# One f32 product for three bf16 products of an edge block's queries, and ScalarE's index list moved to the front of a pair of groups

## The chip, the cores and the metric

The kernel runs on one core of a Trainium2 chip. The metric is the device time of one execution in microseconds; smaller is better. A run's time is the median of several executions. One further execution was profiled, and all rows below come from it. Short names: PE is TensorE, PEld its weight loads, DVE is VectorE, ACT is ScalarE, POOL is GpSimd, SP is SyncE.

## What is computed

The program chains four graph layers over 3125 nodes of 128 features and 103125 edges that are sorted by their target node: an attention layer, two rounds of weighted neighbour sums, three GATv2 layers, and a graph convolution. Only the first layer is touched. What matters of it is this:

```python
Q = (x @ Wq + bq).reshape(n, HEADS, DK)      # 8 heads of 16
K = (x @ Wk + bk).reshape(n, HEADS, DK)
V = (x @ Wv + bv).reshape(n, HEADS, DK)
scores = jnp.sum(Q[tgt] * K[src], axis=-1) / math.sqrt(DK)
...
agg = jax.ops.segment_sum(messages, tgt, num_segments=n).reshape(n, HID)
```

The later neighbour sums need a weighted adjacency matrix, which the same loop builds from `src`, `dst` and `edge_weight`.

## The kernel before

Edges are handled in steps of 128, four steps being a group (512 edges) and two groups a pair; there are 208 groups, 104 pairs. All edges of a step have their targets in one block of 128 nodes. A sweep ahead of the loop (`FirstQueries`, seven groups of four node blocks) computes q, k and v with f32 products. It stores k and v as rows of a table in memory, and splits q into three bf16 tiles `q_part` whose sum is q: `split_steps` copies the leading part to bf16 on ScalarE, subtracts it on VectorE, and does so again. Each engine does its part of the sweep in the order of the steps, all seven groups of one step ahead of the next step.

The loop is `dot_scores_and_adjacency`, written out for eight groups (a turn) and repeated 26 times. Every engine has its own instruction stream and waits on counters of the others. For each group n:

- POOL gathers 4 x 128 rows of k and v by source node (L932) into a ring of eight groups, `rows`. The lists of indices come from ScalarE's `index_ring`, made for a pair at a time, four groups ahead (`ask`, L1242).
- ACT turns the targets of the next group into a one-hot matrix: `off` (L1248) and `hot_t` (L1250), 128 x 512. It copies the group's three finished pairs of adjacency sums from PSUM to `stage` (L1290), issues the DMA that keeps the gathered v (L1258) and one that fetches targets for a later group (L1254). At the front of a pair it reads a table into registers (L1273), waits until a line of `stage` is free (`room`) and until the scores of the group three back are done (`zed`), and makes the index list.
- PE gives each edge its target's q by a product with `hot_t`, three bf16 products for each of the four steps that are summed in PSUM (L1354). It then does the adjacency: three times a small product with zeros that opens sums (L1366) and two f32 products of 128 x 200 (L1369). At the front of a pair its queue loads two register tables (L1346, L919). An f32 product shows as two weight loads and two matmuls in the profile.
- DVE makes the one-hot matrices of the adjacency two groups ahead (L1307, L1313), multiplies the products with the gathered k (`z`, L1326) and reduces to scores (`logits`, L1329).
- SP stores finished adjacency lines.

Of the kernel before, what the change touches and what calls it, by code (L numbers as in the profile page):

```python
# [22 lines left out]
ALU = mybir.AluOpType  # L23
# [4 lines left out]
P = 128  # L28
# [332 lines left out]
        out=grp(dst, g), in0=grp(src, g), scalar=SLOPE, in1=grp(src, g), op0=ALU.mult, op1=ALU.max))  # L361


def split_steps(name, parts, src, after):


    def first(j):
        return lambda eng, g: eng.activation(grp(parts[j], g), grp(src, g), ACT.Copy)

    def rest(j, dst):  # L370
        return lambda eng, g: eng.tensor_tensor(grp(dst, g), grp(src, g), grp(parts[j], g), ALU.subtract)
    return [(name + "0", "scalar", after, first(0)), (name + "r0", "vector", [name + "0"], rest(0, src)),
            (name + "1", "scalar", [name + "r0"], first(1)), (name + "r1", "vector", [name + "1"], rest(1, parts[2]))]


def layernorm_steps(B, name, dst, src, after, gamma=None, beta=None):

    st, mv, rs = B.ln_stats, B.ln_mean_var, B.ln_rstd
# [252 lines left out]
class FirstQueries:  # L631


    def __init__(self, B, parts_ctx, ctx):
        w = {n: B.ins["L0_gnn_" + n] for n in ("Wq", "Wk", "Wv", "bq", "bk", "bv")}
        self.table = B.dram("kv", [NODES_PAD, 2 * D])
        self.parts = [B.sb(parts_ctx, f"q_part{j}", [P, GROUPS * WIDE], BF16, side="right") for j in range(3)]
        q, k_, v_, xt = (B.sb(ctx, n, [P, GROUPS * WIDE], side="right") for n in ("q", "k", "v", "xt"))
        wt = {n: B.sb(ctx, n, [P, D], side="right") for n in w}
        self.loads = Loads(B, [(wt[n][:, :], w[n] if n[0] == "W" else rows_of(w[n], D)) for n in w])  # L640
        steps = transpose_steps(B, "xt", B.x, xt, [])
        before = "xt"
        for dst, c in ((q, "q"), (k_, "k"), (v_, "v")):
            steps.append(matmul_step(c + "mm", B, [(xt, wt["W" + c][:, :])], [before]))
            steps.append(add_row_step(c, dst, B.ps, wt["b" + c], ALU.add, [c + "mm"]))
            before = c
            if c == "q":
                steps += split_steps("qs", self.parts, q, ["q"])
        steps += [store_step("store_k", self.table, 0, k_, ["k"]), store_step("store_v", self.table, D, v_, ["v"])]
        self.sweeps = Sweeps(B, steps)  # L650

# [523 lines left out]
            c.advance(16 * A_COLS)  # L1175


def dot_scores_and_adjacency(B, A, table, heads, query_parts, logits, loads):


    nc = B.nc
# [3 lines left out]
    with ExitStack() as ctx:  # L1185
        rows = B.sb(ctx, "rows", [P, RING_STEPS * width])
        local = B.sb(ctx, "local_ring", [P, LOCALS, WIDE], BF16)
        off = B.sb(ctx, "off", [P, 2, WIDE], BF16)
        hot_t = B.sb(ctx, "hot_t", [P, 2, WIDE], BF16)
        z = B.sb(ctx, "z", [P, 2, WIDE])  # L1190
        lo = B.sb(ctx, "lo_hot", [P, A_HOTS, A_GROUP, P])
        at = B.sb(ctx, "at_hot", [P, A_HOTS, A_GROUP, SPAN])
# [16 lines left out]
        with nc.Block() as block:  # L1209
# [29 lines left out]
            @block.scalar  # L1239
            def _(eng):  # L1240
                def ask(n, q):
                    eng.activation(B.index_ring[:, q * GROUP:(q + 2) * GROUP],  # L1242
                                   B.edge_src[:, bass.ds(n * GROUP, 2 * GROUP)], ACT.Copy).then_inc(index.sem, 1)

                def make_hot_t(n, slot, ring, landed_at):
                    eng.wait_ge(asked.sem, asked.at(1) + n)
                    eng.wait_ge(local_in[ring].sem, landed_at)
                    eng.activation(off[:, slot, :], local[:, ring, :], ACT.Square, bias=B.part[:, 1:2]).then_inc(off_made.sem, 1)  # L1248
                    eng.wait_ge(off_made.sem, off_made.at(1) + n)
                    eng.activation(hot_t[:, slot, :], off[:, slot, :], ACT.Relu, bias=B.part[:, 2:3], scale=-1.0  # L1250
                                   ).then_inc(hot_made.sem, 1)

                def fetch(n, slot):
                    eng.dma_start(local[:, slot, :], bass.AP(tensor=B.local_rows.tensor, offset=n * WIDE,  # L1254
                                                             ap=[[0, P], [1, WIDE]])).then_inc(local_in[slot].sem, 16)

                def keep(n, q):
                    eng.dma_start(over_groups(B.spool[bass.ds(n * P, P), :]), group_rows(q, D)).then_inc(kept[q].sem, 16)  # L1258

                pairs = RING_GROUPS // 2  # L1260
                regs = [[eng.alloc_register(f"evac{B.fresh()}") for j in range(A_TURN // 4)] for h in range(pairs)]
                need = eng.alloc_register(f"need{B.fresh()}")
                for n in range(3):
                    fetch(n, n)
                for q in range(0, AHEAD, 2):
                    ask(q, q)
                make_hot_t(0, 0, 0, local_in[0].at(16))
                with eng.Fori(0, RING_TURNS) as i:
                    for q in range(RING_GROUPS):
                        n = i * RING_GROUPS + q  # L1270
                        if q % 2 == 0:
                            pair = i * (RING_GROUPS // 2) + q // 2
                            eng.load(regs[q // 2], A.evac_table[0:1, bass.ds(pair * (A_TURN // 2), A_TURN // 2)].bitcast(I32))  # L1273
                            twos = [eng.snap(r, donate=True, min_val=0, max_val=(1 << 31) - 1) for r in regs[q // 2]]
                            eng.reg_alu(need, twos[0] // NEED_FIELD, 31, ALU.bitwise_and)
                            eng.wait_ge(room.sem, eng.snap(need, min_val=0, max_val=BLOCKS - 1) + (room.at(0) + 1))
                            eng.wait_ge(zed.sem, zed.at((AHEAD + 2) * 2) + n * 2)
                            ask(n + AHEAD, (q + AHEAD) % RING_GROUPS)
                        eng.wait_ge(off_made.sem, off_made.at(1) + n)
                        fetch(n + 3, (q + 3) % LOCALS)  # L1280
                        ring = (q + 1) % LOCALS
                        make_hot_t(n + 1, (q + 1) % 2, ring, local_in[ring].at(16 * ((q + 1) // LOCALS + 1))
                                   + i * (16 * RING_GROUPS // LOCALS))
                        for k in range(A_PAIRS):
                            j = (q % 2) * A_PAIRS + k
                            eng.wait_ge(summed.sem, summed.at(A_HOTS * A_PAIRS + k + 1) + n * A_PAIRS)
                            eng.wait_ge(copied.sem, copied.at(A_SLOTS + k - 1) + n * A_PAIRS)
                            write = field(twos[j // 2], 16 * (j % 2), READ_FIELD, A_LINE // (2 * WIN) - 1, 2 * WIN)
                            read = field(twos[j // 2], 16 * (j % 2) + READ_FIELD.bit_length() - 1, 8, A_SLOTS - 1, 512) + A_BANK * 512
                            eng.activation(stage[:, :].rearrange("p (h l) -> p h l", l=A_LINE)[:, :, bass.ds(write, 2 * WIN)]  # L1290
                                           .rearrange("p h (w d) -> p h w d", d=WIN),
                                           B.ps[:, bass.ds(read, 512)].rearrange("p (w r) -> p w r", w=2)[:, :, 0:SPAN]
                                           .rearrange("p w (h d) -> p h w d", d=WIN), ACT.Copy).then_inc(copied.sem, 1)
                        for s in range(q * GROUP, (q + 1) * GROUP):
                            eng.wait_ge(landed[s].sem, landed[s].at(16) + i * 16)
                        keep(n, q)
                for r in sum(regs, []) + [need]:
                    eng.free_register(r)
# [34 lines left out]
            def _(eng):  # L1333
# [7 lines left out]
                with eng.Fori(0, RING_TURNS) as i:  # L1341
                    for q in range(RING_GROUPS):
# [7 lines left out]
                        eng.wait_ge(zed.sem, zed.at((RING_GROUPS - 1) * 2) + n * 2)  # L1350
                        for k in range(GROUP):
                            at_block = blocks.block(fours[q % 2], k) * D
                            for j, part in enumerate(query_parts):
                                ins = eng.matmul(B.ps[:, (q % 2) * 512 + k * D:(q % 2) * 512 + (k + 1) * D],  # L1354
                                                 hot_t[:, q % 2, k * P:(k + 1) * P],
                                                 part[:, bass.ds(at_block, D)],
                                                 start=(j == 0), stop=(j == len(query_parts) - 1))
                        ins.then_inc(asked.sem, 1)
                        eng.wait_ge(hots.sem, hots.at(1) + n)
                        eng.wait_ge(weighed.sem, weighed.at(1) + n)  # L1360
# [1423 lines left out]
def attention_layer(B, queries, parts_ctx, allocate):  # L2784
# [5 lines left out]
    with ExitStack() as ctx:  # L2790
# [9 lines left out]
        with ExitStack() as ectx:  # L2800
            logits = B.sb(ectx, "logits", [P, STEPS * heads])
            with ExitStack() as pctx:
                A = AdjacencySteps(B, pctx)
                lay_out_adjacency(B, A, logits)
                dot_scores_and_adjacency(B, A, queries.table, heads, queries.parts, logits, after_loop)
            parts_ctx.close()
            extra = B.sb(ectx, "extra", [P, STEPS * EXTRA])
            segment_softmax(B, heads, 1.0 / (D // heads) ** 0.5, logits, extra)
# [291 lines left out]
```

## Time and profile before

| | us |
|---|---|
| median of 3 runs (6201.57 to 6212.66) | 6204.62 |
| profiled execution | 6184.01 |
| its span, first to last instruction | 6182.2 |

Of that span, the sweep that `FirstQueries` shares with the fetching of edge tables is the stretch from 55.0 to 94.4 us, the loop that from 197 to 1404 us. Over the whole span PE is busy for 71%, DVE 71%, POOL 59%, ACT 44%. Such shares are averages over stages with different limits; the loop has its own. The page's line PEclk, the clock that TensorE was granted in tenths of full speed, is 7 to 9 in the loop.

### The profile page before, as it was taken

Reading aid. Unit: us, or ns where it says so; the run is one execution under the profiler, and the core shown is the slowest. Engines: PE = TensorE matmul, PEld = TensorE weight load, DVE = VectorE, ACT = ScalarE, POOL = GpSimd, SP = SyncE. Lnnn points to the kernel's source line nnn. Section 1 sums busy time; section 2 is a strip of 40 time slices with the busy share of each in tenths; the row PEclk is TensorE's granted clock in tenths of the full one; section 3 lists DMA queues with packets and bytes.
Section 4 is the critical chain, followed back from the end, with each engine's and each line's share of the span. In section 5 each row is a group of like instructions: output and inputs, shape, how many; then the busy total and the mean of one; then the engine's idle time right before and its main releaser. Section 6 shows DMA issues by size and latency. Waiting matters only on the chain. (4 is left out here: it accounts for less than half of the span.)

```text
span 6182.2 us, 118569 instructions
## 1 busy us (share of the span) xinstructions
PE 4411.1 (71%) x22866; PEld 3555.4 (58%) x22867; DVE 4359.4 (71%) x10841; ACT 2709.1 (44%) x6558; POOL 3636.4 (59%) x3882
## 2 busy tenths in 40 slices
PE   2688887884888895676777657667775677677738
PEld 2566666663666354665666546656664566566634
DVE  6777777776666217777777687777776777777754
ACT  1344554554554100555555525555555355455441
POOL 2766776771331003777777657777774777777720
PEclk7788888897999997766676666776666666666669
DMA  3566676772442772333333233333331333333317
GB/s 81 159 188 185 195 203 184 192 195 81 133 133 85 250 263 66 92 82 91 91 86 88 56 79 92 86 87 91 86 87 46 83 85 81 80 85 83 79 25 260
DMA packets 579054, 725.59 MB, mean 117 GB/s; under 512 B 90091, under 2 KB 424770, under 8 KB 578687
## 3 DMA queue, kind: packets, MB, share of 16 engines
q0 software_dynamic: 123968, 282.81, 19.6%
q1 hardware_dynamic: 304800, 350.53, 19.0%
q10 hardware_dynamic: 149918, 88.82, 5.2%
q14 instruction: 317, 2.59, 0.1%
q8 instruction: 51, 0.84, 0.1%
HBM read 601.07 MB, written 120.75 MB: 117 GB/s over the span
## 5 line engine op out<-in xcount | busy, mean ns | idle before, releaser
L1769 POOL DMA_INDIRECT rows<-scratch_gat,index x2496 | 2516.8, 1008 | 1341.4 <-issue 744.6
L2087 PE MATMUL sums<-xr,hot_t 128*128 x5016 | 1018.6, 368 | 152.9 <-DVE z L2006 112.0
L2142 PE MATMUL sums<-mix,vhot 128*128 128x128 f32 x4992 | 1065.4, 380 | 2.1
L932 POOL DMA_INDIRECT rows<-scratch_kv,index_ring x832 | 843.1, 1013 | 356.8 <-issue 239.5
L2087 PEld LDWEIGHTS sums<-xr,hot_t 128*128 128x128 f32 x5016 | 908.1, 271 | 202.9 <-issue 186.7
L2142 PEld LDWEIGHTS sums<-mix,vhot 128*128 128x128 f32 x4992 | 922.9, 277 | 46.2 <-issue 0.9
L1836 ACT ACTIVATE moved_sums<-sums x624 | 372.7, 597 | 1087.4 <-PE sums L2142 978.3
L2006 DVE TENSOR_TENSOR z<-sums,rows 128x512 f32<-128x512 f32 x624 | 429.0, 688 | 543.5 <-DMA rows<-scratch_gat,index 493.0
L1826 ACT ACTIVATE vhot<-iota,edge_local 128x128 f32<-128x128 f32 x2496 | 789.4, 390 | 0.0
L1369 PE MATMUL sums<-at_hot,lo_hot 128*128 128x200 f32 x2496 | 654.8, 416 | 3.4
L1369 PEld LDWEIGHTS sums<-at_hot,lo_hot 128*128 128x128 f32 x2496 | 499.4, 231 | 61.0 <-issue 25.1
L1992 DVE TENSOR_TENSOR mix<-rows,alpha 128x256 f32<-128x256 f32 x1248 | 472.8, 420 | 62.6 <-PE sums L2142 17.5
L2011 DVE SCALAR_TENSOR_TENSOR z<-z,gat_a 128x256 f32<-128x256 f32 x1248 | 476.0, 423 | 21.4
L1830 ACT ACTIVATE vhot<-vhot,part 128x512 f32<-128x512 f32 x624 | 450.3, 722 | 20.3
L2017 DVE TENSOR_REDUCE logits<-z 128x16 f32<-128x512 f32 (+1 forms) x624 | 428.8, 687 | 40.3
L1354 PE MATMUL sums<-q_part,hot_t 128*128 x2496 | 330.2, 235 | 175.8 <-issue 125.8
L1354 PEld LDWEIGHTS sums<-q_part,hot_t 128*128 128x128 bf16 x2496 | 229.9, 103 | 299.6 <-issue 244.3
L1290 ACT ACTIVATE stage<-sums x624 | 299.8, 499 | 162.4 <-PE sums L1369 129.0
L2138 PE MATMUL sums<-zeros 128*128 128x8 bf16 x624 | 116.4, 187 | 333.0 <-DVE sums L1979 142.8
L1313 DVE TENSOR_SCALAR lo_hot<-iota,adj_lo,adj_w 128x128 f32<-128x128 f32 x1260 | 349.4, 367 | 0.0
L1307 DVE TENSOR_TENSOR at_hot<-adj_iota,adj_at 128x400 f32<-128x400 f32 x630 | 323.8, 569 | 8.6 <-PEq L1335 8.5
L2138 PEld LDWEIGHTS sums<-zeros 128*128 128x128 bf16 x624 | 67.7, 108 | 448.3 <-issue 447.5
(511 smaller groups left out, 6178.5 us busy)
## 6 DMA issues: line engine op xcount, KB each, us to landing
piece<-scratch_adj SPq DMA_DIRECT2D x90, 1280.0 KB, 6.2
local_ring<-scratch_local_rows SPq DMA_DIRECT2D x633, 128.0 KB
scratch_spool<-rows ACTq DMA_DIRECT2D x208, 256.0 KB, 3.2
vals<-scratch_spool SPq DMA_DIRECT2D x208, 256.0 KB, 2.6
scratch_adj<-stage SPq DMA_DIRECT2D x25, 1600.0 KB
rows<-scratch_gat,index POOLq DMA_INDIRECT x2496
local_ring<-scratch_local_rows ACTq DMA_DIRECT2D x211, 128.0 KB
mask<-scratch_masks SPq DMA_DIRECT2D x234, 80.1 KB
```

The lines of the kernel that those rows point to most:

```text
L932: eng.indirect_dma_start(slots[:, s * width:(s + 1) * width], None, table, bass.IndirectOffsetOnAxis(ap=B.index_ring[:, s:s + 1], axis=0)) ...
L1354: ins = eng.matmul(B.ps[:, (q % 2) * 512 + k * D:(q % 2) * 512 + (k + 1) * D], hot_t[:, q % 2, k * P:(k + 1) * P], part[:, bass.ds(at_bloc ...
L1369: ins = eng.matmul(B.ps[:, bass.ds(here, SPAN)], lo[:, q % A_HOTS, k, :], at[:, q % A_HOTS, k, :], start=False, stop=True, skip_group_chec ...
L1769: eng.indirect_dma_start(rows[:, slot, q, k * LINE:(k + 1) * LINE], None, table, bass.IndirectOffsetOnAxis(ap=index[:, slot, s:s + 1], axis=0)
L1826: ins = eng.activation(hot[:, v % MIXES, k * P:(k + 1) * P], B.iota[:, :], ACT.Square, scale=-1.0, bias=B.edge_local[:, bass.ds(m * GROUP ...
L1830: eng.activation(hot[:, v % MIXES, :], hot[:, v % MIXES, :], ACT.Relu, bias=B.part[:, 2:3], scale=-4.0).then_inc(hot_v.sem, 1)
L1992: ins = eng.tensor_tensor(over_groups(mix[:, v % MIXES, :])[:, half, :].rearrange("p k (h d) -> p k h d", h=heads), lined(rows[:, of, v, : ...
L2006: eng.tensor_tensor(over_groups(zz), over_groups(B.bank(ASK_BANK + q % 2)), lined(rows[:, slot, q, :])[:, :, 0:D], ALU.add).then_inc(zed.s ...
L2011: ins = eng.scalar_tensor_tensor(out=half, in0=half, scalar=0.0, in1=a, op0=ALU.max, op1=ALU.mult)
L2017: eng.tensor_reduce(in_portion(lg[:, slot, 0:R], q), zz.rearrange("p (k h d) -> p k h d", k=GROUP, h=heads), X_AXIS, ALU.add).then_inc(red ...
L2087: ins = eng.matmul(B.ps[:, at + k * D:at + (k + 1) * D], hot_t[:, slot, k * P:(k + 1) * P], queries[:, bass.ds(at_block, D)], start=True, ...
L2142: ins = eng.matmul(B.ps[:, bass.ds(of_block * D, D)], hot[:, v % MIXES, k * P:(k + 1) * P], mix[:, v % MIXES, k * D:(k + 1) * D], start=Fa ...
```

## The change

The split of q is dropped; q stays as one f32 tile. `hot_t` becomes f32, and each step of 128 edges gets one f32 product with the block of q. In ScalarE's stream the index list of a pair, with its wait for `zed`, stands ahead of the register load and the wait for `room`.

```diff
-        self.parts = [B.sb(parts_ctx, f"q_part{j}", [P, GROUPS * WIDE], BF16, side="right") for j in range(3)]
-        q, k_, v_, xt = (B.sb(ctx, n, [P, GROUPS * WIDE], side="right") for n in ("q", "k", "v", "xt"))
+        self.q = q = B.sb(parts_ctx, "q", [P, GROUPS * WIDE], side="right")
+        k_, v_, xt = (B.sb(ctx, n, [P, GROUPS * WIDE], side="right") for n in ("k", "v", "xt"))
...
-            if c == "q":
-                steps += split_steps("qs", self.parts, q, ["q"])
...
-        hot_t = B.sb(ctx, "hot_t", [P, 2, WIDE], BF16)
+        hot_t = B.sb(ctx, "hot_t", [P, 2, WIDE])
...
+                            eng.wait_ge(zed.sem, zed.at((AHEAD + 2) * 2) + n * 2)
+                            ask(n + AHEAD, (q + AHEAD) % RING_GROUPS)
                             eng.load(regs[q // 2], A.evac_table[0:1, bass.ds(pair * (A_TURN // 2), A_TURN // 2)].bitcast(I32))
...
                             eng.wait_ge(room.sem, eng.snap(need, min_val=0, max_val=BLOCKS - 1) + (room.at(0) + 1))
-                            eng.wait_ge(zed.sem, zed.at((AHEAD + 2) * 2) + n * 2)
-                            ask(n + AHEAD, (q + AHEAD) % RING_GROUPS)
...
-                            for j, part in enumerate(query_parts):
-                                ins = eng.matmul(B.ps[:, (q % 2) * 512 + k * D:(q % 2) * 512 + (k + 1) * D],
-                                                 hot_t[:, q % 2, k * P:(k + 1) * P],
-                                                 part[:, bass.ds(at_block, D)],
-                                                 start=(j == 0), stop=(j == len(query_parts) - 1))
+                            ins = eng.matmul(B.ps[:, (q % 2) * 512 + k * D:(q % 2) * 512 + (k + 1) * D],
+                                             hot_t[:, q % 2, k * P:(k + 1) * P], queries[:, bass.ds(at_block, D)],
+                                             start=True, stop=True)
```

On PE, the first step's product of an even group, right behind the register tables, stands like this before (ISA rows are register work and waits of the queue; `q_part_23` to `q_part_25` are the three parts):

```order
L1349 REGISTER_ALU
L1350 ISA
L1354 ISA
L1354 MATMUL sums<-q_part_23,hot_t 128x128
L1354 REGISTER_ALU
L1354 MATMUL sums<-q_part_24,hot_t 128x128
L1354 REGISTER_ALU
L1354 MATMUL sums<-q_part_25,hot_t 128x128
```

and like this in the changed kernel, where line numbers are 12 to 15 lower:

```order
L1335 REGISTER_ALU
L1336 ISA
L1339 ISA
L1339 MATMUL sums<-q,hot_t 128x128
L1339 ISA
L1339 MATMUL sums<-q,hot_t 128x128
```

The third MATMUL row of the first fence closes step one there; in the second fence the second one already belongs to step two, and the two register instructions between parts are gone.

On ACT, the front of a pair at the start of a turn stands like this before (the DMA is the fetch of targets):

```order
L1268 ISA
L1273 TENSOR_LOAD adj_evac_table
L1275 REGISTER_ALU x2
L1276 ISA
L1277 ISA
L1242 ISA
L1242 ACTIVATE index_ring<-edge_src 128x8
L1279 REGISTER_ALU
L1254 ISA
L1254 DMA local_ring<-scratch_local_rows 128x512
```

and like this in the changed kernel:

```order
L1254 ISA
L1228 ISA
L1228 ACTIVATE index_ring<-edge_src 128x8
L1261 ISA
L1261 TENSOR_LOAD adj_evac_table
L1263 REGISTER_ALU x2
L1264 ISA
L1265 REGISTER_ALU
L1240 ISA
L1240 DMA local_ring<-scratch_local_rows 128x512
```

The list has moved ahead of the load and of the `room` wait (L1276 before, L1264 now); the fetch stands behind both, as before.

## Rows read from the trace of the kernel before

**Rows 1.** Busy time, granted clock and DMA share by stretch: the sweep, the loop.

```profile
55.00:94.40 39.40, 24.55 (x187) 24.17 (x185) 22.38 (x35) 11.70 (x20) 14.88 (x15) 0.82 0.63 117
...
197.00:1404.00 1207.00, 992.48 (x5616) 786.81 (x5616) 919.61 (x2296) 609.01 (x1146) 841.62 (x831) 0.85 0.69 191
```

Columns: stretch and its length, busy time (and instructions) of PE, PEld, DVE, ACT and POOL, granted clock, DMA share, GB/s.

**Rows 2.** Groups of instructions in the loop: busy, mean ns | idle before and releasers.

```profile
L932 POOL DMA_INDIRECT rows<-scratch_kv,index_ring x831 | 842.1, 1013 | 348.1 <-issue 239.5 <-ACT index_ring L1242 108.5
```

**Rows 3.** Waits in the loop: total us, times, longest us.

```profile
POOL rows L932 <- issue: 239.5, 770, 1.3
DVE z L1326 <- PE sums L1354: 232.1, 167, 5.3
...
POOL rows L932 <- ACT index_ring L1242: 108.5, 61, 3.6
...
ACT index_ring L1242 <- DVE z L1326: 62.7, 27, 3.3
...
DVE z L1326 <- DMA rows<-scratch_kv,index_ring: 11.3, 10, 4.0
```

**Rows 4.** One pair by stage: odd adjacency, idle, even product, even adjacency, odd product.

```profile
799.95:802.69 2.74, 2.69 (x15) 2.17 (x15) 2.59 (x6) 2.18 (x4) 2.13 (x3) 1.00 0.86 194
802.69:804.31 1.62, 0.01 (x1) 0.00 (x1) 1.62 (x7) 0.65 (x2) 1.05 (x2) 1.00 0.65 173
804.31:806.36 2.05, 1.79 (x12) 1.13 (x13) 0.16 (x1) 0.04 (x1) 1.70 (x2) 1.00 0.76 201
806.36:810.32 3.96, 3.95 (x15) 3.51 (x16) 3.73 (x9) 2.51 (x5) 2.58 (x4) 0.59 0.49 132
810.32:811.19 0.87, 0.87 (x14) 0.76 (x13) 0.75 (x3) 0.04 (x1) 0.71 (x1) 0.91 0.53 151
```

**Rows 5.** Register loads in the loop, by line: ns minimum/median/maximum.

```profile
L1346 PEldq TENSOR_LOAD <-adj_pe_table x103: 763/865/3342, 207.6 to 1391.7; - x103
...
L919 PEldq TENSOR_LOAD <-blocks x103: 528/545/2342, 208.7 to 1392.6; - x103
...
L1273 ACTq TENSOR_LOAD <-adj_evac_table x104: 708/1122/3262, 198.4 to 1393.9; - x104
```

**Rows 6.** The adjacency of an early even group, by stretch.

```profile
245.34:250.32 4.98, 4.98 (x17) 4.36 (x18) 4.22 (x11) 2.66 (x5) 3.76 (x5) 0.50 0.57 155
```

**Rows 7.** Two groups of f32 query products in the second layer's loop, by stretch.

```profile
2489.87:2490.85 0.98, 0.97 (x8) 0.97 (x8) 0.95 (x3) 0.98 (x4) 0.95 (x1) 1.00 0.90 303
2497.47:2499.50 2.03, 2.03 (x9) 1.78 (x8) 2.00 (x5) 1.76 (x6) 1.46 (x2) 0.50 0.36 52
```

**Rows 8.** Timeline of ACT in that pair: start us, us, engine, line, operation.

```profile
803.14 0.50 ACT L1290 ACTIVATE stage<-sums  x1 [0.30 <-ACT stage L1290]
803.46 0.56 ACTq L1258 DMA_DIRECT2D scratch_spool<-rows  x1
806.32 0.21 ACT L1242 ACTIVATE index_ring<-edge_src 128x8 int32 x1 [2.68 <-issue]
...
807.85 0.72 ACT L1250 ACTIVATE hot_t<-off,part 128x512 bf16<-128x512 bf16 x1
...
811.15 0.50 ACT L1290 ACTIVATE stage<-sums  x1 [0.89 <-PE sums L1369]
...
813.66 0.72 ACT L1250 ACTIVATE hot_t<-off,part 128x512 bf16<-128x512 bf16 x1
```

**Rows 9.** Groups of instructions in the sweep, columns as in Rows 2.

```profile
L329 PE MATMUL sums<-Wv,xt 128*128 128x128 f32 x56 | 9.4, 349 | 3.8 <-DVE k L339 3.8
...
L371 DVE TENSOR_TENSOR q_part<-q,q_part 128x512 bf16<-128x512 f32 x7 | 4.5, 701 | 0.0
L371 DVE TENSOR_TENSOR q<-q,q_part 128x512 f32<-128x512 f32 x7 | 4.4, 698 | 0.0
```

**Rows 10.** A ScalarE instruction of later layers, columns as in Rows 2.

```profile
L1830 ACT ACTIVATE vhot<-vhot,part 128x512 f32<-128x512 f32 x624 | 450.3, 722 | 20.3
```

**Rows 11.** Timeline of POOL: the loop's last gather.

```profile
1385.44 0.95 POOL L932 DMA_INDIRECT rows<-scratch_kv,index_ring  x1 [0.30 <-issue]
```

More of the change, by code:

```diff
@@ L361, in leaky_step @@
         out=grp(dst, g), in0=grp(src, g), scalar=SLOPE, in1=grp(src, g), op0=ALU.mult, op1=ALU.max))
[L364 to L373, printed above, removed]
 def layernorm_steps(B, name, dst, src, after, gamma=None, beta=None):
@@ L1175, in lay_out_adjacency, with dot_scores_and_adjacency @@
             c.advance(16 * A_COLS)
-def dot_scores_and_adjacency(B, A, table, heads, query_parts, logits, loads):
+def dot_scores_and_adjacency(B, A, table, heads, queries, logits, loads):
     nc = B.nc
@@ L2804, in attention_layer @@
                 lay_out_adjacency(B, A, logits)
-                dot_scores_and_adjacency(B, A, queries.table, heads, queries.parts, logits, after_loop)
+                dot_scores_and_adjacency(B, A, queries.table, heads, queries.q, logits, after_loop)
             parts_ctx.close()
```

## The prediction

> **What bounds the kernel now.** I read the stretches first [rows 1]: the change touches the sweep before the loop (39.4 us) and the first layer's loop (1207.0 us); after 1404 us the programs are the same. The loop runs 104 pairs of groups, 1207.0/104 = 11.6 us each. The loop's lines [rows 2] then give what each engine needs. GpSimd runs 831 recorded gathers (of 832) at 1013 ns, with 0.31 us of issue between two (239.5 us over 770 waits [rows 3]): 1.32 us each, 8 x 1.32 = 10.6 us a pair. VectorE needs 919.6/104 = 8.8 us [rows 1].
>
> The waits [rows 3] show that the gathers, though close to the pace, don't set it. GpSimd waits 108.5 us for index lists, and VectorE waits only 11.3 us for gathered rows against 232.1 us for TensorE's query products. So the products come last.
>
> One pair cut into stages [rows 4] shows why they are late. After an odd group's adjacency TensorE is idle for 1.62 us, in which its queue loads two register tables (0.87 and 0.55 us, medians [rows 5]). Then twelve bf16 products take 2.05 us at a granted clock of 1.00, though the same twelve take 0.87 us in the odd group, where they were queued behind the adjacency. So in the even group the queue sets the pace, not the array. Behind this thin stretch the clock is taken down (0.59), and the adjacency takes 3.96 us where the odd group's took 2.74 us with its drain; a group wholly at 0.50 took 4.98 us [rows 6]. A group's adjacency is the same work each time, so the clock alone costs up to 2.2 us.
>
> **The change part by part.**
>
> *Product at a pair's start.* Twelve products with eight register instructions between them become four f32 products, which the profile will show as eight loads and eight matmuls. The second layer's loop has the same form: from an empty queue the eight loads take 0.98 us at clock 1.00 and 2.03 us at 0.50 with their matmuls [rows 7]. To these 0.98 us I add the 0.2 us that the queue needs to the adjacency's first load (2.05 us less TensorE's busy 1.79 us is 0.26 us now [rows 4]): 1.2 us in place of 2.05 us. That is -0.85 us a pair, -88 us in 104 pairs. Bounds: at 0.50 it is 2.03 + 0.2 = 2.2 us, a loss of 0.2 us; the -88 us hold as long as the clock here stays at 1.00.
>
> *Product in the odd group.* Queued behind the adjacency, 0.87 us become 0.98 us: +0.1 us. Where the queue was empty it gains the same 0.85 us. How the odd groups divide can't be seen in one row, so I take the middle, -0.35 us a pair, -36 us; bounds +11 and -88 us. The Trainium skill ("FP8 and Floating Point Precision", TensorE Precision Notes) says that true FP32 takes four passes through the array; three bf16 products are three, so by this rule alone each group would cost a third more, 0.87 x 4/3 = 1.16 us, 0.29 us more. The rows agree that f32 is slower where the array sets the pace (0.98 against 0.87 us).
>
> *Clock.* The thin stretch before the drop shortens from 1.62 + 2.05 us to 1.62 + 1.2 us, with the array nearly full in the second part. If the low stretch behind it goes, up to 3.96 - 2.4 = 1.5 us a pair come back (2.4: the odd group's 2.74 us less a last matmul's drain of 0.3). The loop's mean of 0.85 [rows 1] says that 30% of it, 362 us, run at 0.50. I count nothing here, as the next limit takes the gain: TensorE's path is 11.6 - 0.85 - 0.35 = 10.4 us a pair without it, already under GpSimd's 10.6.
>
> *Index list first.* ScalarE now makes the list after the register load (median 1.12, maximum 3.26 us [rows 5]), at 806.32 us in the pair shown [rows 8], where the DMA ahead was issued by 804.0. The list would come about 1.1 + 0.5 us earlier. It takes 0.2 us, and the load then stands behind it; fetch, `off` and `hot_t` behind both start when they did, as the sum is the same. Today this is worth nothing, since rows land long before they are read (11.3 us of waits). Once GpSimd sets the pace it removes its 108.5 us of waits. Its danger is the wait ahead of the list: for scores of the third group back. If that held ScalarE, the load could no longer hide in it. The waits [rows 3] put 62.7 us in 27 waits there, so at worst 27 x 1.6 = 43 us; I take 0, because VectorE's wait for products is a group's, not three groups', and what ended last in those 27 can be an earlier update of the same count.
>
> *Split removed.* VectorE's fourteen subtractions (4.5 + 4.4 us) stood between the q and the k sums, and TensorE waited 3.8 us for k [rows 9]. So between 3.8 and 8.9 us go; I take 5, because k's and v's stores and GpSimd's own gathers end in the same block and hide part. `hot_t` in f32 costs ScalarE nothing: its instruction takes 0.72 us in bf16 [rows 8], and one from f32 to f32 of the same 128x512 takes 722 ns [rows 10].
>
> *What holds next.* GpSimd: 832 x 1.32 = 1098 us of gathers, and behind them the last group's landing, scores and store (now the loop ends 17.6 us after the last gather, at 1386.4 [rows 11]; I take 10). That is 1108 us in place of 1207, so at most -99 us. ScalarE: from an odd group's third `stage` copy (803.14) to the list `hot_t` of the next odd group (807.85 + 0.72) 5.4 us, from an even group's third copy (811.15) to the next list (813.66 + 0.72) 3.2 us, and two more copies of 0.5 us in each: 10.6 us [rows 8], in a pair that begins a turn and so has the loop's branch in it. The three engines thus need 10.4 to 10.6 us, and waits between equals cost something. Of TensorE's -88 - 36 = -124 us the loop can take 99; I take -90, 9 us above the floor.
>
> **Sum.** -90 - 5 = -95 us. Against the profiled execution (6184.0 us, span 6182.2) that is 6089 us; the median before is 6204.6, 20.6 above it, so 6110 us. A change under 0.2% (12 us) can't be told from none.
>
> **The rivals.**
>
> 1. *ScalarE's list sets the pace.* The chain odd adjacency, copy, register load, `hot_t`, odd product, odd adjacency closes once a pair: 0.4 + 5.4 + 0.3 + 1.2 + 2.7 = 10.0 us. (The 0.4 is from the adjacency's end at 802.69 [rows 4] to the copy at 803.14 [rows 8]; the 0.3 for ScalarE's hand-over to TensorE is taken from it, a little less.) If a third of the odd groups run at 0.50 (product +1.0, adjacency +2.2), it is 11.1 us, and the loop gains 0.5 x 104 = 52 us: 6204.6 - 57 = 6148 us. For it: ScalarE's long loads. Against: odd groups run at 0.91 to 1.00 in the pair shown.
>
> 2. *Slower: the odd product now waits for `hot_t` on an empty queue, and the clock falls behind it.* Same chain, in most odd groups at 0.50: it passes 11.6 us when half of them do (1.6/3.2). With four in five it is 12.6 us, +100 us: 6300 us. For it: the second layer's f32 loop has stretches at 0.50. Against: the wait is short (10.0 against 10.4 us of TensorE's own work).
>
> 3. *Slower: the array, not the queue, is the limit in both groups.* Per unit of clock the twelve took 0.87 x 0.91 = 0.79 us [rows 4], the f32 eight 0.98 [rows 7]; at the loop's 0.85 that is 0.93 and 1.15 us, so 208 x 0.22 = +46 us, less 5: 6246 us. This is the case in which the Trainium skill's rule on four passes, above, would decide. The 2.05 us at full clock for work of 0.87 speak against it.
>
> 4. *Gathers stretch.* With the DMA at 0.69 already [rows 1], faster issue could slow them: at 1.45 us each (832 x 1.45 = 1206) nothing is gained but the 5 us of the sweep: 6200 us. Single gathers are all near 1.0 us, so this is unlikely.
>
> 5. *Gathers shorten and the clock comes back.* Many gathers take 0.95 us, as the last does [rows 11]: at 0.95 + 0.31 = 1.26 us all would take 1048 us, and ScalarE's chain, 10.0 us a pair, 1040. With 10 us behind, the loop takes 1058: -149 - 5, 6051 us.
>
> **How the numbers follow.** Forecast (-80 to -105 us): 0.60. Rival 1: 0.20, rival 2: 0.04, rival 3: 0.03, rival 4: 0.05, rival 5: 0.08. Both ends of the range: the floor with all of the sweep, -99 - 9 = -108, and 16 us of rival 5's 50, gives 6080; rival 1 with a little more than a third of the odd groups slow, -40 us in all, gives 6165. Faster: forecast, rivals 1 and 5 and a little of 4, 0.89; same 0.04; slower: rivals 2 and 3, 0.07.
>
> **What would show it.** Right: the even group's product near 1.2 us and the odd one's near 1.0; PEclk of the loop over 0.88; GpSimd's wait for index lists under 30 us, and VectorE's wait for gathered rows well over 11.3 us, as the gathers now set the pace; loop near 1117 us, k's sums right behind q's. Wrong: gathers of 1.4 us, odd adjacencies at 0.50, or TensorE waiting for `hot_t` for over 1 us a pair.

## The result

| | before | changed |
|---|---|---|
| median, us (8 runs each, one chip) | 6201.36 (6192.18 to 6212.66) | 6088.68 (6077.86 to 6096.26) |
| ratio, 95% interval | | 0.9817 [0.9805, 0.9829] |
| profiled execution, us | 6184.01 | 6084.34 |

The kernel is 112.7 us faster by its medians and 99.7 us by the two profiled executions. 6110 us was forecast, in 6080 to 6165.

### The profile after

The loop by one stretch, from the first gather to the end of the last copy to `stage` (columns as in [rows 1]):

```profile
189.00:1302.00 1113.00, 838.21 (x4788) 714.12 (x4786) 917.45 (x2301) 593.58 (x1146) 839.09 (x832) 0.92 0.74 208
```

The same bounds before are 195.2 and 1403.6 us: 1208.4 us have become 1112.6, and 6.2 us more went ahead of the loop. VectorE's and GpSimd's busy times are what they were; TensorE is busy for 154 us less, and its clock went from 0.85 to 0.92. Groups of instructions in the loop (columns as in [rows 2]):

```profile
L918 POOL DMA_INDIRECT rows<-scratch_kv,index_ring x832 | 839.1, 1009 | 269.7 <-issue 239.9 <-ACT index_ring L1228 29.8
L1339 PE MATMUL sums<-q,hot_t 128*128 x1664 | 255.8, 300 | 269.1 <-issue 145.7 <-ACT hot_t L1236 112.4 <-DVE logits L1315 6.7
L1236 ACT ACTIVATE hot_t<-off,part 128x512 f32<-128x512 bf16 x209 | 150.8, 722 | 6.8
```

The waits in the loop (total us, times, longest us) answer to [rows 3]:

```profile
POOL rows L918 <- issue: 239.9, 787, 0.3
DVE z L1312 <- PE sums L1339: 139.1, 127, 5.4
PE sums L1339 <- ACT hot_t L1236: 112.4, 96, 3.1
POOL rows L918 <- ACT index_ring L1228: 29.8, 45, 8.7
DVE z L1312 <- DMA rows<-scratch_kv,index_ring: 19.2, 12, 4.4
```

The gathers now run almost without a pause: 787 follow the one before at once. Of the 29.8 us for lists, 8.7 are the wait of the very first, and most of the others are no longer than the 0.3 us that lie between any two gathers: only four pauses exceed 0.4 us, 9.0 us in all, where there were 63 with 113.7 us before. But VectorE still waits for products, not for rows, and the last copy ends 12.5 us after the last gather. Ahead of TensorE's products a wait for `hot_t` of 112.4 us stands, which was 45.5 us (48 times) before.

Three groups of the loop by stage (odd adjacency, idle, even product, even adjacency, idle, odd product), and an even product and its adjacency 10 us earlier; they answer to [rows 4]:

```profile
715.95:718.45 2.50, 2.50 (x17) 2.05 (x14) 2.18 (x4) 1.22 (x3) 1.92 (x2) 1.00 0.69 174
718.45:719.64 1.19, 0.01 (x2) 0.01 (x1) 1.19 (x5) 1.19 (x4) 1.01 (x1) 1.00 0.82 197
719.64:720.73 1.09, 1.09 (x9) 0.97 (x9) 1.00 (x4) 0.49 (x1) 0.79 (x2) 1.00 0.45 131
720.73:723.47 2.74, 2.69 (x16) 2.15 (x15) 2.49 (x5) 0.59 (x2) 2.13 (x3) 1.00 0.96 275
723.47:724.86 1.39, 0.00 (x1) 0.00 (x1) 1.39 (x6) 1.36 (x4) 1.08 (x2) 1.00 1.06 303
724.86:725.94 1.08, 1.08 (x9) 0.97 (x9) 0.54 (x3) 0.96 (x3) 0.78 (x2) 1.00 1.10 354
709.75:710.85 1.10, 1.10 (x9) 0.98 (x9) 0.27 (x2) 0.21 (x1) 0.84 (x1) 1.00 0.72 185
710.85:715.03 4.18, 4.18 (x16) 3.73 (x16) 3.66 (x9) 2.13 (x4) 3.22 (x4) 0.59 0.60 180
```

The even product takes 1.1 us, and TensorE is busy through it. The adjacency behind it takes 2.74 us at a clock of 1.00, but still 4.18 us at 0.59 in the pair before: the low stretches became fewer, they did not go. Of the 104 even adjacencies 59 took over 3.5 us before, at a clock of 0.50 to 0.61, and 29 do so now; of the odd ones 8 and 3.

One pair is not the loop. The table adds the same stages over all 104 pairs, from the starts of the records on TensorE's timeline: product to the first load of the adjacency; from there to the start of its last matmul; from there to the next product (idle, with up to 0.2 to 0.3 us of that matmul). Its last columns belong to experiments below.

| us over the loop | before | changed | one_bf16 | same_three | act_late_again |
|---|---|---|---|---|---|
| even product | 210 | 123 | 92 | 115 | 125 |
| even adjacency | 356 | 296 | 303 | 324 | 305 |
| to the odd product | 48 | 123 | 223 | 108 | 59 |
| odd product | 144 | 104 | 98 | 95 | 99 |
| odd adjacency | 261 | 254 | 386 | 259 | 259 |
| to the even product | 184 | 208 | 112 | 211 | 241 |
| sum | 1203 | 1108 | 1214 | 1112 | 1088 |

So the change took 127 us out of the products and 67 us out of the adjacencies, whose work is unchanged (the clock), and gave 99 us back as idle time ahead of products.

In the sweep (columns as in [rows 9]) v's sums no longer wait for VectorE's k, and TensorE's three products follow each other:

```profile
L329 PE MATMUL sums<-Wv,xt 128*128 128x128 f32 x56 | 6.4, 275 | 0.0
L339 DVE TENSOR_TENSOR q<-sums,bq 128x512 f32<-128x512 f32 x7 | 4.8, 692 | 9.1 <-PE sums L329 9.1
L339 DVE TENSOR_TENSOR k<-sums,bk 128x512 f32<-128x512 f32 x7 | 4.8, 692 | 1.4 <-PE sums L329 1.4
```

### The profile page after: what moved, and what is told of

Its sections match the earlier page's. It is cut to its first block and busy times, and to the rows that moved or that the text cites. A ratio compares the mean times of both kernels' runs of the same rounds, so it can differ in the third digit from the quotient of the medians.

```text
span 6082.5 us, 115291 instructions
## 1 busy us (share of the span) xinstructions
PE 4275.6 (70%) x22034; PEld 3494.8 (57%) x22035; DVE 4348.0 (71%) x10827; ACT 2684.1 (44%) x6544; POOL 3629.9 (60%) x3882
## 5 line engine op out<-in xcount | busy, mean ns | idle before, releaser
L1353 PE MATMUL sums<-at_hot,lo_hot 128*128 128x200 f32 x2496 | 576.0, 379 | 4.2
L1353 PEld LDWEIGHTS sums<-at_hot,lo_hot 128*128 128x128 f32 x2496 | 441.5, 208 | 55.3 <-issue 12.0
L1339 PE MATMUL sums<-q,hot_t 128*128 x1664 | 255.8, 300 | 269.1 <-issue 145.7
L1339 PEld LDWEIGHTS sums<-q,hot_t 128*128 128x128 f32 x1664 | 220.2, 202 | 322.7 <-issue 322.6
L1234 ACT ACTIVATE off<-local_ring,part 128x512 bf16<-128x512 bf16 x209 | 150.9, 722 | 382.7 <-issue 303.4
```

The source lines that it names most:

```text
L1353: ins = eng.matmul(B.ps[:, bass.ds(here, SPAN)], lo[:, q % A_HOTS, k, :], at[:, q % A_HOTS, k, :], start=False, stop=True, skip_group_chec ...
```

## The experiments

Theory A is the forecast: with the products short, the gathers set the pace. Theory B: TensorE's queue and ScalarE's chain still set it. A first set of four kernels takes the change apart; the kernel before, run beside them, has a median of 6194.18 us (19 runs). Times of different sets are compared by their ratio to it.

### f32_only: the list back behind the register load

```diff
-                            eng.wait_ge(zed.sem, zed.at((AHEAD + 2) * 2) + n * 2)
-                            ask(n + AHEAD, (q + AHEAD) % RING_GROUPS)
                             eng.load(regs[q // 2], A.evac_table[...])
...
                             eng.wait_ge(room.sem, ...)
+                            eng.wait_ge(zed.sem, zed.at((AHEAD + 2) * 2) + n * 2)
+                            ask(n + AHEAD, (q + AHEAD) % RING_GROUPS)
```

> The change without its second part: one f32 product per edge block, and the index list back behind the register load and the room wait. Theory A (the gathers set the pace of the loop, as forecast): in the changed kernel GpSimd starts a pair within 2.6 us of the end of its list in 23 of 102 pairs; a list that comes 1.6 us later delays it there, so about +25 us against the changed kernel, 6114 us. Theory B (TensorE's queue and ScalarE's chain still set the pace, and the gathered rows wait some 8 us to be read): the delay is taken from that slack, within 6 us of the changed kernel, 6089 us, with GpSimd's waits for lists up from 30 to over 60 us.

6075.27 us (6070.65 to 6087.58), ratio 0.9818 [0.9795, 0.984]. Its loop and two of its waits:

```profile
188.00:1294.10 1106.10, 838.59 (x4788) 714.95 (x4786) 915.23 (x2301) 594.13 (x1146) 840.60 (x832) 0.92 0.74 209
...
DVE z L1312 <- DMA rows<-scratch_kv,index_ring: 28.2, 18, 5.4
POOL rows L918 <- ACT index_ring L1228: 23.9, 29, 8.4
```

The f32 product alone has the whole gain: theory B's time, not the 6114 us of A. But GpSimd's waits for lists have gone without the new order, where theory B had them rise to over 60 us.

### ask_only: the list first, with three bf16 products and the split

Against the kernel before:

```diff
+                            eng.wait_ge(zed.sem, zed.at((AHEAD + 2) * 2) + n * 2)
+                            ask(n + AHEAD, (q + AHEAD) % RING_GROUPS)
                             eng.load(regs[q // 2], A.evac_table[...])
...
                             eng.wait_ge(room.sem, ...)
-                            eng.wait_ge(zed.sem, zed.at((AHEAD + 2) * 2) + n * 2)
-                            ask(n + AHEAD, (q + AHEAD) % RING_GROUPS)
```

> The kernel before with only the index list moved ahead of the register load; three bf16 products remain. Both theories: nothing in the time, within 10 us of the kernel before (6201 us), since rows land 12 us before they are read there; GpSimd's waits for lists fall from 108 us. If it gains 30 us or more, the order on ScalarE's queue has a worth of its own that neither theory has.

6190.63 us, ratio 0.9995 [0.9981, 1.0008]; the loop, and GpSimd's wait:

```profile
195.20:1414.90 1219.70, 991.52 (x5620) 784.05 (x5618) 918.40 (x2301) 606.79 (x1146) 840.07 (x832) 0.85 0.69 190
...
POOL rows L932 <- ACT index_ring L1242: 126.6, 56, 8.7
...
ACT index_ring L1242 <- DVE z L1326: 0.6, 1, 0.6
```

No difference that this measurement can tell: the list's place alone is worth nothing here. The waits for lists, expected to fall, did not: 117.9 us without the very first, 108.5 before. ScalarE hardly waits for scores ahead of a list here; a list is late because ScalarE's stream comes to its place late.

### keep_split: the changed kernel, with the split still made and not used

```diff
+            if c == "q":
+                steps += split_steps("qs", self.parts, q, ["q"], self.rest)
```

> The changed kernel with the split of q into three bf16 tiles kept in the sweep ahead of the loop; nobody reads the three tiles. The 6 us by which the loop starts earlier in the changed kernel come back if VectorE's fourteen subtractions were their cause: +6 us, 6095 us, loop unchanged at 1113 us. If the stores and the gathers of the sweep set its end, the loop starts as early as in the changed kernel: 6089 us.

6089.07 us, ratio 0.9833 [0.9813, 0.9852]. In its sweep VectorE's subtractions and TensorE's wait for k are back, and the first gather starts at 196.17 us, not at 189.02:

```profile
L329 PE MATMUL sums<-Wv,xt 128*128 128x128 f32 x56 | 8.1, 316 | 3.8 <-DVE k L339 3.8
L371 DVE TENSOR_TENSOR q_part<-q_rest,q_part 128x512 bf16<-128x512 f32 x7 | 4.5, 702 | 0.0
...
196.17 1.31 POOL L934 DMA_INDIRECT rows<-scratch_kv,index_ring  x1 [10.52 <-ACT index_ring L1244]
```

The 6 to 7 us ahead of the loop are those of the split. The total does not show them apart: the intervals of this ratio and the changed kernel's overlap, and the loop, expected unchanged, took 1120.7 us here, 8 us more, for a reason that was not sought.

### one_bf16: one bf16 product in place of the f32 one

```diff
-        self.q = q = B.sb(parts_ctx, "q", [P, GROUPS * WIDE], side="right")
+        self.q = q = B.sb(parts_ctx, "q", [P, GROUPS * WIDE], BF16, side="right")
...
-        hot_t = B.sb(ctx, "hot_t", [P, 2, WIDE])
+        hot_t = B.sb(ctx, "hot_t", [P, 2, WIDE], BF16)
```

This kernel leaves out two of the three parts of q.

> The changed kernel with q and hot_t in bf16 and a single bf16 product per block: two of the three parts of q are left out. The array's work on the product falls to a quarter of the f32 form, the number of instructions that TensorE's queue issues stays. Theory A: the loop is unchanged, within 10 us of 1113 us, total 6089 us. Theory B with the array as its limit: the odd group's product falls from 1.0 to about 0.5 us and the loop gains 30 to 50 us. Theory B with the queue and ScalarE's chain as its limit: even product near 1.1 us, loop within 15 us of the changed kernel's; lower if the granted clock falls with the work taken out (loop clock under 0.85, adjacencies of 4.4 us, loop 20 to 60 us longer).

6183.29 us (10 runs, 6155.16 to 6189.79), ratio 0.9975 [0.9957, 0.9993]: nearly the whole gain is gone. A loop 20 to 60 us longer was named for a lower clock; it is 106 us longer. The loop; then an odd product with its adjacency; then waits in the loop:

```profile
189.60:1408.10 1218.50, 910.38 (x3952) 708.03 (x3952) 922.63 (x2301) 601.06 (x1146) 836.51 (x832) 0.78 0.68 190
...
710.60:711.70 1.10, 0.95 (x4) 0.39 (x5) 0.11 (x1) 0.95 (x3) 0.80 (x2) 0.77 0.61 172
711.70:716.50 4.80, 4.76 (x15) 4.13 (x16) 4.43 (x11) 2.34 (x4) 3.62 (x4) 0.50 0.73 185
...
DVE z L1312 <- PE sums L1339: 247.2, 178, 4.6
PE sums L1339 <- ACT hot_t L1236: 207.9, 99, 3.9
```

The products are still shorter than the f32 ones (92 + 98 us against 123 + 104 in the table), but the granted clock fell to 0.78, TensorE was busy for 910 us in place of 838 with far fewer instructions, and the odd adjacencies, 254 us in the changed kernel, take 386 us: 77 of 104 took over 3.5 us, 3 in the changed kernel. Their sums reach ScalarE later, `hot_t` comes later, and TensorE stands longer ahead of the next product. This is the mechanism of rival 2, in a kernel whose products are shorter than those of the changed one.

A second set of kernels, with 6193.36 us before (7 runs), asked what holds the loop now.

### act_late: ScalarE's register load and its wait for `room` behind `hot_t`

```diff
-                            eng.load(regs[q // 2], A.evac_table[...])
-                            twos = [...]
-                            eng.reg_alu(need, ...)
-                            eng.wait_ge(room.sem, ...)
                         eng.wait_ge(off_made.sem, off_made.at(1) + n)
                         fetch(n + 3, (q + 3) % LOCALS)
...
                         make_hot_t(n + 1, ...)
+                        if q % 2 == 0:
+                            eng.load(regs[q // 2], A.evac_table[...])
...
+                            eng.wait_ge(room.sem, ...)
```

> The changed kernel with ScalarE's register load (and the room wait) moved behind the one-hot list of the next group, ahead of the stage copies that need it: 1.2 to 1.5 us leave the chain from an odd group's third copy to the next odd group's list. Theory A (gathers set the pace): the loop stays at 1106 to 1113 us, total within 8 us of the changed kernel. Theory B (TensorE's queue and ScalarE's chain set the pace): TensorE's 112 us of waits for hot_t fall under 60 us and the loop gains 15 to 40 us, down to GpSimd's 1098 + 10; then VectorE's waits for gathered rows, 19 us now, rise over 60 us.

6078.85 us (6067.53 to 6085.26), ratio 0.9816 [0.9799, 0.9832]. VectorE's waits for rows rose to 154.7 us, as theory B has it; TensorE's waits for `hot_t`, which were to fall under 60 us, are 142.7 us. It was run again beside the changed kernel, and its rows stand there.

### late_loads: TensorE's slot table behind the products as well

```diff
-                            eng.load(regs[q // 2], A.pe_table[...])
-                            slots = [...]
                             fours = blocks.load(q, 2, n)
...
                         ins.then_inc(asked.sem, 1)
+                        if q % 2 == 0:
+                            eng.load(regs[q // 2], A.pe_table[...])
+                            slots = [...]
```

> As the kernel with ScalarE's late register load, and TensorE's slot table (0.87 us, at times over 3 us) loaded behind the query products, where only the adjacency needs it. Theory A: the loop stays at 1106 to 1113 us. Theory B: TensorE's idle time ahead of even products, 2.0 us from the last adjacency product, falls to about 1.2 us; its path is then well under GpSimd's 10.6 us a pair, the gathers become the pace, VectorE's waits for rows rise over 100 us, and the loop ends near 1098 + 10 us, 5 to 10 us under the changed kernel.

6077.5 us (6069.69 to 6084.17), ratio 0.9814 [0.9797, 0.983]; the loop:

```profile
190.50:1288.90 1098.40, 859.20 (x4788) 744.72 (x4786) 909.01 (x2301) 610.99 (x1146) 840.34 (x832) 0.89 0.77 211
...
DVE z L1313 <- DMA rows<-scratch_kv,index_ring: 156.1, 92, 6.1
```

No more than act_late: another 1.3 us in the median.

### same_three: three bf16 products of one and the same tile

```diff
-                            ins = eng.matmul(..., queries[:, bass.ds(at_block, D)], start=True, stop=True)
+                            for j in range(3):
+                                ins = eng.matmul(..., queries[:, bass.ds(at_block, D)], start=True, stop=True)
```

with q and `hot_t` in bf16 as in one_bf16. Two of the three parts of q are left out here too.

> The changed kernel with q and hot_t in bf16 and three bf16 products per block that all read the same tile, so that no register instruction stands between the three; two parts of q are left out. The array gets the work of the kernel before, TensorE's queue nearly that of the changed one. If the thin stretch at a pair's start (register instructions between the products) was what cost time before: even product 1.1 to 1.3 us where the kernel before has 2.0, granted clock of the loop 0.87 or more, loop 1105 to 1150 us. If the f32 form's greater work is needed to hold the clock: clock 0.80 to 0.86, loop 1150 to 1210 us.

One run, 6096.16 us; the loop:

```profile
189.40:1305.80 1116.40, 838.25 (x5620) 684.16 (x5618) 918.08 (x2301) 594.70 (x1146) 839.30 (x832) 0.89 0.75 207
```

Twelve bf16 products a group, as before the change, but one address for three: 4 us from the changed kernel's loop. So what the change removed is the register work between products. And against one_bf16, two more products per step, which add nothing but work for the array, make the loop 102 us shorter, at a clock of 0.89 in place of 0.78 (87 us between the times, 6183.29 and the single 6096.16).

### thin_store: the adjacency's stores cut from 1.6 MB to 64 KB each

```diff
-                    eng.dma_start(B.adj[bass.ds(b * P, P), :].rearrange("p (h d) -> p h d", d=P),
-                                  lines[:, :, bass.ds((b % 2) * P, P)]).then_inc(stored.sem, 16)
+                    eng.dma_start(B.adj[bass.ds(b * P, P), 0:P],
+                                  stage[:, bass.ds((b % 2) * P, P)]).then_inc(stored.sem, 16)
```

> The changed kernel with each of the 25 adjacency stores cut from 1.6 MB to 64 KB inside the loop (the adjacency is filled with x ahead of the loop and is wrong; the fill adds time, so only the loop counts). If these stores are what makes register loads take 3 us and more once a turn: no load over 2 us, and the fifteen stalls of 5 us ahead of even products go. Theory A: the loop still takes 1100 to 1113 us. Theory B: TensorE's path loses 15 x 3.5 = 50 us, until the gathers bind: loop 1098 to 1105 us, VectorE's waits for rows over 60 us.

The rest of the adjacency is filled ahead of the loop with other numbers. One run, 6171.65 us, with some 99 us of that filling, so only the loop compares. The loop, a wait in it, and then the register loads of ScalarE and of TensorE's slot table in this kernel (ns minimum/median/maximum):

```profile
288.40:1388.90 1100.50, 837.62 (x4788) 705.57 (x4786) 913.27 (x2299) 593.06 (x1146) 844.51 (x832) 0.94 0.67 176
...
DVE z L1320 <- DMA rows<-scratch_kv,index_ring: 152.7, 133, 3.2
...
L1269 ACTq TENSOR_LOAD <-adj_evac_table x104: 740/1238/1412, 291.4 to 1380.0; - x104
...
L1340 PEldq TENSOR_LOAD <-adj_pe_table x104: 763/772/1645, 286.6 to 1377.5; - x104
```

and in the changed kernel:

```profile
L1261 ACTq TENSOR_LOAD <-adj_evac_table x104: 711/1244/3258, 191.5 to 1292.9; - x104
...
L1332 PEldq TENSOR_LOAD <-adj_pe_table x104: 763/782/3137, 187.3 to 1290.4; - x104
```

Without the large stores no load of ScalarE is longer than 1.41 us and none of TensorE's longer than 1.65 us, and VectorE waits for rows. The long loads come with the stores: in the changed kernel all sixteen of ScalarE over 2 us begin 1.0 to 6.6 us after the issue of a store. A small store also frees its line of `stage` sooner, but that wait was short already: ScalarE waited 6.8 us for SyncE in the whole changed loop.

### The last runs: which version is fastest, and is the list's place worth anything where the gathers pace

In this set the kernel before has 6197.56 us (8 runs). list_last is act_late with the list moved behind the wait for `room`:

```diff
-                            eng.wait_ge(zed.sem, zed.at((AHEAD + 2) * 2) + n * 2)
-                            ask(n + AHEAD, (q + AHEAD) % RING_GROUPS)
...
                             eng.wait_ge(room.sem, ...)
+                            eng.wait_ge(zed.sem, zed.at((AHEAD + 2) * 2) + n * 2)
+                            ask(n + AHEAD, (q + AHEAD) % RING_GROUPS)
```

> The changed kernel once more, beside the next two. Both theories: 6075 to 6096 us, loop 1107 to 1117 us, VectorE's waits for gathered rows 10 to 30 us.

> ScalarE's register load and the wait for room behind hot_t, once more, now beside the changed kernel on one chip. The theory that the gathers then set the pace alone: loop 1095 to 1101 us, VectorE's waits for gathered rows over 120 us, and a time 8 to 16 us under the changed kernel's. The rival, that TensorE's queue and ScalarE's chain set it as much as before: within 4 us of the changed kernel.

> As the run before, and the index list behind the register load and the wait for room again (the change's second edit undone where the gathers set the pace). If a list made first is worth something once GpSimd paces, as the prediction said: GpSimd waits 60 us or more for lists, loop 1140 to 1200 us, 40 us or more above the run before. The rival, that lists made four groups ahead are in time in either place: GpSimd's waits for lists under 35 us, time within 6 us of the run before.

| 5 runs each | median, us | ratio, 95% interval | span, us |
|---|---|---|---|
| after_again | 6087.99 (6075.97 to 6100.11) | 0.9829 [0.981, 0.9847] | 6074.2 |
| act_late_again | 6075.98 (6065.46 to 6084.18) | 0.981 [0.9794, 0.9826] | 6063.7 |
| list_last | 6079.11 (6074.74 to 6079.98) | 0.9808 [0.9793, 0.9824] | 6075.4 |

act_late_again, the loop (here to the last scores, which end 2.8 us after the last copy), its waits and its register load:

```profile
189.80:1287.30 1097.50, 843.17 (x4785) 727.73 (x4784) 907.78 (x2301) 610.26 (x1146) 838.44 (x832) 0.91 0.77 211
...
DVE z L1313 <- DMA rows<-scratch_kv,index_ring: 153.5, 102, 5.0
PE sums L1340 <- ACT hot_t L1236: 153.4, 90, 4.1
ACT index_ring L1228 <- DVE z L1313: 103.3, 59, 4.5
POOL rows L918 <- ACT index_ring L1228: 14.2, 20, 8.4
...
L1267 ACTq TENSOR_LOAD <-adj_evac_table x104: 702/715/3227, 194.1 to 1277.6; - x104
```

list_last, the same (last scores 3.0 us after the last copy):

```profile
188.90:1288.10 1099.20, 846.27 (x4788) 725.86 (x4786) 908.36 (x2301) 610.62 (x1146) 839.83 (x832) 0.91 0.77 211
...
DVE z L1313 <- DMA rows<-scratch_kv,index_ring: 155.6, 95, 5.1
POOL rows L918 <- ACT index_ring L1228: 13.0, 15, 8.7
```

With the register load out of `hot_t`'s way VectorE reads the rows as they land: 153.5 us of waits for them in place of 19.2 (28.5 in after_again). Here the gathers set the pace: no pause between two of them exceeds 0.4 us. TensorE's waits for `hot_t` did not shrink (153.4 us for 112.4), as ScalarE now waits for scores and these for rows. Of the 12 us from after_again's loop (1109.5 us) to this one, 5 lie between the first gather and the last (1097.0 to 1091.8 us), 7 behind the last (12.5 to 5.8 us). act_late is ahead of the changed kernel by 12.0 us of medians in this set and by 10.5 us of span, but the ranges and the intervals overlap: at the edge of what can be told. The list's place makes 3 us, not told from none, even here, where 40 us or more would have borne out the prediction.

## Why the prediction came out as it did

- **Even product: right.** 2.05 to 1.2 us was forecast, -88 us; measured over the loop 210 to 123 us, -87. same_three shows the reason given, the queue's register work, and not the f32 format. The kernel before shows it too: eleven of its even products ran at 0.50 to 0.52 and took 2.01 to 2.04 us, as long as those at 1.00. One of them:

```profile
449.20:451.22 2.02, 1.85 (x12) 1.19 (x13) 0.13 (x1) 1.52 (x3) 0.94 (x1) 0.50 1.06 347
```

  In the changed kernel 88 took about 1.1 us; 16 ran at about 0.50 and took up to 1.65 us, not the 2.2 us of the bound.
- **Odd product: the size right, by luck.** -36 us forecast as a middle of two cases, -40 measured (144 to 104). The row behind it was misread: 0.87 us [rows 4] begins in the adjacency, whose last matmul starts 0.26 us before the product's first, and the twelve take 0.62 us by themselves. Nor were there two cases. Of the 80 odd products that began within 0.35 us of the start of the adjacency's last matmul, 27 took under 1 us, 28 about 1.16 us at a mean clock of 0.61, and 25 about 1.79 us at 1.00; the other 24 took 2.01. Now 31 begin so and take 0.78 us, and 73 take about 1.08. A middle taken without a count met that sum.
- **"Clock ... I count nothing here": mis-weighed.** The adjacencies got 67 us shorter at unchanged work, with the loop's clock at 0.92 for 0.85, and the idle time took 99 us, so the two nearly cancel, as the sentence behind it ("the next limit takes the gain") said. But the clock was no spare: one_bf16 has shorter products still, and with the clock at 0.78 the whole loop gain is lost. The runs stand in one order: fewest products, 0.78; twelve of one tile, 0.89; f32, 0.92. The Trainium skill ("TensorE: Matmul & The Clock Gate", Part 1) says that the throttled state is the default and that activity releases it; these three runs agree in direction.
- **"The gathers now set the pace": right to within some 15 us, but not by the sign named.** GpSimd pauses for 9.0 us in all, and its gathers run from 189.0 to 1289.1 us, 1100 us against the 1098 forecast; behind them come 12.5 us for 10. But the sign, VectorE's wait for gathered rows "well over 11.3", was 19.2 us in 12 waits, and 139.1 us went to products. TensorE and ScalarE kept the gathers' pace some way behind them; the working itself had all three engines at 10.4 to 10.6 us a pair, and rival 1's chain took its share (`hot_t` 45.5 to 112.4 us) without its price. act_late and late_loads by their order, and thin_store by its stores, put the gathers alone in front and end at 1097.5 us (act_late_again), 1098.4 and 1103.1, each to the last scores. The sign "TensorE waiting for `hot_t` for over 1 us a pair", named as one of the wrong case, came too (1.1 us a pair) and tells nothing: act_late_again, with the shorter loop, has 1.5.
- **"Once GpSimd sets the pace" the list first "removes its 108.5 us of waits": wrong.** Those waits went in f32_only without it and stayed in ask_only with it. The runs fit a wait that comes with the length of the loop and not with the order: a list is made four groups ahead, when ScalarE's stream comes to it, and GpSimd stands where the rest of the loop is slower than the gathers (129.9 us in one_bf16, list first). list_last, where the gathers do pace, loses nothing that can be told. The danger named, a longer wait for scores, was 5.2 us in the changed kernel for 62.7 before, and 103.3 in act_late_again without a cost.
- **Split: right.** -5 us forecast, 6.2 measured (first gather 195.2 to 189.0), and back in keep_split. `hot_t` in f32 costs ScalarE nothing, as forecast: 722 ns in both.
- **Array passes (rival 3): a price was real, the place not.** In groups whose product is queued behind an adjacency at clock 1.00, it went from 0.62 to 0.78 us:

```profile
599.19:599.81 0.62, 0.62 (x13) 0.62 (x12) 0.00 (x0) 0.03 (x1) 0.62 (x1) 1.00 0.67 178
...
562.46:563.24 0.78, 0.78 (x8) 0.78 (x8) 0.78 (x4) 0.53 (x2) 0.48 (x1) 1.00 1.13 344
```

  (the first is of before, the second of the changed kernel; each the shortest of its loop). The Trainium skill's four passes against three ("FP8 and Floating Point Precision", TensorE Precision Notes) would make 0.83 of 0.62 us, by estimate. These 0.16 us, for the 0.22 of rival 3, fall on the 35 of 208 groups that are so placed now, and decide nothing.
- **The sum.** -95 us forecast, -99.7 in the profiles: loop -96 for -90, sweep -6 for -5, and 2 us lost behind the loop. The remaining 16 of the 21 us by which 6110 us was too high come from the assumption that the median would lie 20.6 us above the profile again; it lay 4.3 above. That is no stage of the kernel: in after_again it is 12 us.

## What to carry to other kernels

Look for a stretch in which TensorE's instructions wait for their own queue's register work: a product of 2 us where the queued one takes 0.6, and as long at half the clock, is the sign; fewer, longer instructions cured it here. Before thinning TensorE's work further, ask what the clock will do behind it: here two thirds less product work (same_three to one_bf16) cost 102 us of loop. When three engines need the same time per iteration, no one of them shows as the limit; free one of the others, as act_late did, to see which is left.

## What the hardware showed

- TensorE's queue took 2.02 us for twelve products with two register instructions between those of a step, at a granted clock of 1.00 and of 0.50 alike, and 1.11 us (median) for twelve without them (same_three).
- Register loads of some 0.7 to 1.2 us stretch to over 3 us behind stores of 1.6 MB, and not behind stores of 64 KB (thin_store, 1.41 us at most on ScalarE). The Trainium skill ("DMA: Bandwidth & Descriptors", Latency and other measured facts) has about 0.6 us as the floor of such a load. The rows here go below it, and they decide: 0.53 us for two registers [rows 5], 0.25 us for SyncE's one (25 loads in the changed loop, 0.255 at the median).
- ScalarE's load took 1.24 us at the median at the front of a pair behind the list, 1.19 ahead of it (f32_only), and 0.715 us behind `hot_t`; in that last kernel TensorE's load of its slot table went from 0.78 to 1.23 us (act_late_again). Why was not tried.
- Less array work can lower the granted clock so far that the kernel as a whole is slower: 0.92 to 0.78, TensorE's busy time 838 to 910 us with 836 matmuls fewer.
